# Node update between two gathers: h x W1 computed during the aggregation, W2 joined with the attention weights

## Chip, core and metric

The kernel runs on one core of a Trainium2 chip. The metric is the device time of one execution, in microseconds (us). TensorE, VectorE, ScalarE, GpSimd and SyncE (SP) each work through their own list of instructions and wait for one another by semaphores; in the profile they are PE, DVE, ACT, POOL and SP.

## What is computed

N = 6250 nodes with 256 features. A graph layer over 106250 weighted edges sorted by destination, then a second, attention-like graph layer whose result is the gate of four experts per node.

```python
# layer 1, x normalized to mean 0 and variance 1 per node
h   = relu(xn @ Wp.T + bp)                       # 6250 x 128
agg = sqrt(segment_sum(w[:, None] * (h**2)[src], dst))
x   = x + h @ W1.T + b1 + agg @ W2.T + b2        # W1, W2: 256 x 128
# layer 2, xn = layernorm(x)
f     = xn @ W_gat                               # 4 heads x 4
a_src = (f * att_src).sum(-1); a_dst = (f * att_dst).sum(-1)
# edge softmax of leaky_relu(a_src[src] + a_dst[dst]) per dst, over 131072 edges and one loop per node,
# weighted sum of f[src], layernorm, top 2 of 4 experts -> gates
x = x + sum_e gate_e * (gelu(xn @ mW1[e] + mb1[e]) @ mW2[e] + mb2[e])
```

## The kernel before

Nodes are padded to 49 tiles of 128 (NT), in 7 groups of 7 (NG, GT). x stays in SBUF in x_all (128 x 49 x 256); hT and aggT hold h and the aggregate with features on the partitions.

**First gather (aggregation).** The edges are 104 groups (GG) of 8 x 128. For each group GpSimd issues 8 indirect DMAs (gather_group, L452) that fetch rows of h squared from hp_tab into one of two slots of a ring; it goes on to group g when the matmuls of group g-2 are done (mm_done). VectorE builds one-hots (one_hots, L1038); TensorE multiplies (aggregate, L762) into one PSUM bank; VectorE adds the 128 columns to aggT (add_window, L1046). In the same loop VectorE sorts the keys of the second layer's edges. This is a list made by plan_steps: each step has one group and as much other work as an estimated BUDGET of 7 us holds: sorting stages, "turn" (TensorE transposes the keys, L770, VectorE copies them back, L1124), histograms, "bias" (add_bias, L1212: b1 + b2 added to x_all, 128 x 1792 at a time), positions and marks. The list has 86 steps, the rest of the 104 groups run in a loop. Order within a step: TensorE does the transposes or histogram matmuls, then aggregate(g); VectorE does one_hots(g), the other work, then add_window(g-1).

**Node update.** The marker agg_done (VectorE, L1267) starts it. It runs in groups of 7 tiles: GpSimd copies hT to h_now2 (copy_h, L480), ScalarE takes the square root of aggT (roots, L585), TensorE computes h x W1 + root x W2 per tile into PSUM (outputs, L824 and L825, 256 columns each), VectorE adds that to x_all (L1274) and computes statistics (L1277, L1281), ScalarE normalizes (L591, L595), TensorE transposes (turn, L835), ScalarE copies to xn2T (L603), TensorE multiplies by W_gat (L841), VectorE copies (L1292), TensorE transposes back (features, L849), and VectorE writes tab and adst: features and logits (L1298 to L1304). SP stores x, tab and adst; GpSimd scatters adst to the edges' table, one indirect DMA per tile (scatter_logits, L486), three groups behind.

**Second gather.** When all is stored, GpSimd issues 800 indirect DMAs of 128 rows (gather_chunk, L501), in chunks of 32. VectorE scans each chunk; ScalarE has an exponential per chunk between its work for the experts. TensorE computes the experts beside it (up, down). Before its first chunk VectorE prepares the bias table of the experts (L1332 to L1340, two SBUF inputs in half of them). Behind the gather come the carries between rows, the gates and the combination.

## Time and profile before

| | us |
|---|---|
| median of 3 runs | 2525.25 |
| lowest, highest | 2522.78, 2525.38 |
| profiled execution | 2522.39 |
| its span, first to last instruction | 2520.6 |
| GpSimd busy | 1729.4 |
| TensorE, VectorE, ScalarE busy | 1437.1, 1168.5, 349.6 |

The profile shows one execution. A group row gives the line, the engine, the operation, what is written and read, the count, then the busy time and the mean length in ns, and the idle time ahead of these instructions with what ended it; "issue" means that nothing in the profile was waited for. Records of pipelined matmuls overlap, so that their pace is read from start to start.

### The profile page before, as it was taken

The page shows a single profiled execution, that of the slowest core. Times are in us where ns is not written, and L with a number is a line of the kernel's source. Part 1 is how long each engine was busy: PE and PEld are TensorE (multiplying, and loading weights), DVE is VectorE, ACT ScalarE, POOL GpSimd, SP SyncE. Part 2 cuts the span into 40 slices and gives each one's busy share as a digit, 9 for nine tenths or more (in the row PEclk, how much of TensorE's full clock was granted, in tenths as well). Part 3 has the DMA queues.
Part 4 walks back from the last instruction along what each step waited for, and adds up shares of the span by engine and source line. Part 5 has one row for each costly group of instructions (what it writes and reads, how often), then busy time and mean ns, then how long its engine had stood idle before and what let it go on. Part 6 is the DMA issues. An engine that isn't in the chain of part 4 may idle for free.

```text
span 2520.6 us, 22712 instructions
## 1 busy us (share of the span) xinstructions
PE 1437.1 (57%) x6355; PEld 1026.0 (41%) x6355; DVE 1168.5 (46%) x3143; ACT 349.6 (14%) x531; POOL 1729.4 (69%) x1758
## 2 busy tenths in 40 slices
PE   4433443343544443333777999999967878776000
PEld 3332333333544442333544656565534544444000
DVE  7577576667889885222453121211212121211398
ACT  2200000000000000000342332323312221222000
POOL 1477777777777777777257777777777777777530
PEclk9756565565666666566898999999978989888555
DMA  8221111112222211111133222222222211222765
GB/s 215 60 90 46 48 48 48 48 49 58 55 54 55 61 53 45 52 52 51 42 81 111 48 52 45 51 45 51 45 51 52 45 22 45 51 45 52 211 225 210
DMA packets 144760, 174.61 MB, mean 69 GB/s; under 512 B 61166, under 2 KB 113656, under 8 KB 144563
## 3 DMA queue, kind: packets, MB, share of 16 engines
q0 software_dynamic: 55424, 65.19, 12.2%
q1 hardware_dynamic: 76327, 76.53, 9.7%
q10 hardware_dynamic: 12940, 32.09, 3.7%
q8 instruction: 28, 0.46, 0.1%
q14 instruction: 41, 0.34, 0.0%
HBM read 114.90 MB, written 59.31 MB: 69 GB/s over the span
## 4 chain that ended last, share of the span: by engine, by line
POOL 65%; issue 22%; DVE 5%; PE 5%; DMA 1%; SPq 1%; ACT 1%; DVEq 0%; POOLq 0%; ACTq 0%
POOL ring L452 33%; POOL big_h L501 30%; DVE big_x L1525 2%; PE ps L824 1%; PE ps L729 1%; PE ps L825 1%; PE ps L841 1%; SPq L319 1%; POOL big_h L521 0%; PE ps L835 0%; PE ps L719 0%; DMA big_h<-carry_tab 0%; POOL adst_edge L486 0%; ACT big_t L603 0%; DVE big_t L1009 0%
## 5 line engine op out<-in xcount | busy, mean ns | idle before, releaser
L452 POOL DMA_INDIRECT ring<-hp_tab,g_cols x832 | 842.7, 1013 | 270.6 <-issue 265.6
L501 POOL DMA_INDIRECT big_h<-src_tab,s_src x800 | 766.9, 959 | 243.8 <-issue 243.8
L762 PE MATMUL ps<-ring 128*128 128x128 f32 x1664 | 385.1, 425 | 674.1 <-issue 498.1
L762 PEld LDWEIGHTS ps<-ring 128*128 128x128 f32 x1664 | 359.5, 328 | 694.9 <-issue 664.9
L879 PE MATMUL ps<-big_t,big_x 128*128 (+1 forms) x896 | 382.2, 583 | 139.5 <-ACT big_x L628 120.4
L891 PE MATMUL ps<-big_x 128*112 128x256 f32 x1792 | 440.5, 389 | 10.0 <-ACT big_x L628 10.0
L1357 DVE TENSOR_TENSOR big_h<-big_h 128x128 f32<-128x128 f32 x25 | 7.6, 305 | 789.5 <-DMA big_h<-src_tab,s_src 789.5
L891 PEld LDWEIGHTS ps<-big_x 128*112 128x112 f32 x1792 | 304.2, 177 | 104.5 <-issue 21.4
L879 PEld LDWEIGHTS ps<-big_t,big_x 128*128 128x128 f32 x896 | 178.7, 205 | 311.0 <-issue 218.2
L1038 DVE TENSOR_SCALAR ring<-iota_row,g_cols 128x128 f32<-128x128 f32 x832 | 227.6, 366 | 5.4 <-PE ps L729 3.4
L585 ACT ACTIVATE hp_sb<-big_h 128x896 f32 (+1 forms) x7 | 6.7, 954 | 1145.9 <-DVE scrap L1267 1120.5
L1046 DVE TENSOR_TENSOR big_h<-big_h,ps 128x128 f32 x104 | 30.0, 288 | 279.0 <-PE ps L762 252.3
L628 ACT ACTIVATE big_x<-ps,b1m 128x448 f32<-128x448 f32 x224 | 134.1, 634 | 139.5 <-PE ps L879 138.6
L1140 DVE TENSOR_TENSOR big_t<-ps,big_t 128x2048 bf16<-128x2048 f32 x64 | 145.8, 2278 | 0.0
L645 ACT ACTIVATE ring<-ps 112x512 f32<-112x512 f32 x112 | 61.0, 601 | 292.7 <-PE ps L893 292.7
L1374 DVE TENSOR_TENSOR_SCAN big_h<-big_h,run 128x32 f32<-128x32 f32 x500 | 99.9, 287 | 0.9
L1143 DVE TENSOR_TENSOR big_t<-ps,big_t 128x1024 bf16<-128x1024 f32 x64 | 77.4, 1209 | 0.0
L893 PE MATMUL ps<-big_x,ones_bf 3*112 3x256 bf16 x224 | 70.0, 313 | 0.0
L521 POOL DMA_INDIRECT big_h<-rec_tab,e_idx x49 | 47.2, 964 | 29.7 <-DVE big_h L1390 15.1
L1105 DVE TENSOR_TENSOR big_t<-big_t 128x256 f32<-128x256 f32 x180 | 65.0, 422 | 1.2
L486 POOL DMA_INDIRECT adst_edge<-adst,st_idx x49 | 49.7, 1014 | 20.6 <-issue 13.4
L1525 DVE SCALAR_TENSOR_TENSOR big_x<-big_t,big_h,big_x 128x256 f32 (+1 forms) x148 | 61.6, 480 | 3.6 <-DVE big_x L1525 0.9
(285 smaller groups left out, 1088.6 us busy)
## 6 DMA issues: line engine op xcount, KB each, us to landing
y_tab<-ring ACTq DMA_DIRECT2D x14, 1792.0 KB, 7.7
big_t<-y_tab SPq DMA_DIRECT2D x9, 2048.0 KB, 10.1
ring<-hp_tab,g_cols POOLq DMA_INDIRECT x832
big_h<-src_tab,s_src POOLq DMA_INDIRECT x800
rec_tab<-big_h SPq DMA_DIRECT2D x25, 384.0 KB
big_x<-x SPq DMA_DIRECT2D x7, 896.0 KB, 11.6
x_tab<-big_x SPq DMA_DIRECT2D x7, 896.0 KB, 4.6
big_x<-x_tab SPq DMA_DIRECT2D x1, 6272.0 KB, 22.3
```

Of the source, the lines that this page charges most:

```text
L452: pool.indirect_dma_start(out=g_ring[:, g % 2, j, :], out_offset=None, in_=hp_tab, in_offset=bass.IndirectOffsetOnAxis(ap=srcT[:, g, j:j + ...
L501: pool.indirect_dma_start(out=rec_in[:, s, j, :], out_offset=None, in_=src_tab, in_offset=bass.IndirectOffsetOnAxis(ap=s_src[:, c * CH + j ...
L628: nc.scalar.activation(hid[:, e % 2, f, :], ps[:, f, 0:MB], ACT.Gelu, bias=b1m[:, e * FB + f:e * FB + f + 1]).then_inc(gelu_done, 1)
L762: mm = nc.tensor.matmul(ps[:, s, 0:P], g_ring[:, s, j, :], oh_ring[:, s, j, :], start=(j == 0), stop=(j == ET - 1))
L879: mm = nc.tensor.matmul(ps[:, f, 0:MB], w1m[:, e, k, f * P:(f + 1) * P], xn2T[:, k, bass.ds(b * MB, MB)], start=(k == 0), stop=(k == KD - 1))
L891: nc.tensor.matmul(at, hid[:, e % 2, f, q * MQ:(q + 1) * MQ], w2m[:, e, f, :], start=(f == 0), stop=False)
L893: nc.tensor.matmul(at, ones_bf[:, :], b2_parts[:, e, :], start=False, stop=True).then_inc(dn_mm, 1)
L1038: op = V.tensor_scalar(oh_ring[:, s, j, :], iota_row[:, :], at[0], at[1], ALU.is_equal, ALU.mult)
L1140: V.tensor_tensor(oh_lo[:, c % 2], bc(iota_ps.unsqueeze(1), [P, HIST_CH, P]), bc(lo_bf[:, cols].unsqueeze(2), [P, HIST_CH, P]), ALU.is_equ ...
L1143: V.tensor_tensor(oh_hi[:, c % 2], bc(iota_ps[:, 0:64].unsqueeze(1), [P, HIST_CH, 64]), bc(hi_bf[:, cols].unsqueeze(2), [P, HIST_CH, 64]), ...
L1374: op = V.tensor_tensor_scan(rec_out[:, s, :, n], dq[:, 0, :, h], vals[:, :, h, k], run[:, n:n + 1], ALU.mult, ALU.add)
L1525: ops.append(V.scalar_tensor_tensor(out=acc, in0=y_in[s][:, k, e, :], scalar=gate, in1=acc, op0=ALU.mult, op1=ALU.add))
```

## The change

- During the aggregation, for each pair of tiles (PAIRS = 25): TensorE computes h x W1 and, by a matmul with one row of ones, b1 + b2 (base_outputs); VectorE adds this to x_all (add_base). The pair is then transposed (turn_base), ScalarE copies it (keep_base), TensorE multiplies it by wext (base_features, 28 columns) and ScalarE puts that into feat (keep_base_features). wext holds W_gat less its column means and its products with att_src and att_dst; ahead of the first step VectorE makes it, and w2_sb gets 28 more columns, W2 x wext. The bias steps and the copies of h on GpSimd are gone.
- In the update, in 9 parts of 2 to 7 tiles (PARTS): square root, then per tile two matmuls with the root as weights, 256 columns and 28 columns; VectorE adds both results, computes the statistics and scales feat by 1/deviation. feat holds tab and adst. The features no longer go through the normalized, transposed x.
- The normalized, transposed x for the experts is made in 13 units of 4 tiles: ScalarE normalizes, TensorE transposes, VectorE copies to xn2T. TensorE and VectorE do that behind all parts, ScalarE does its first four units between parts.
- SP stores by parts, the features ahead of x; the expert weights wait for normalized units too. Some PSUM banks are other ones. Loops of the update are unrolled.

The core of the diff:

```diff
 RW = 24
+FW = RW + HEADS
+PAIRS = (NT + 1) // 2
+PARTS = [(0, 2), (2, 6), (6, 12), (12, 18), (18, 24), (24, 30), (30, 36), (36, 42), (42, 49)]
+UNIT = 4
+UNITS = (NT + UNIT - 1) // UNIT
...
-            with sp.Fori(0, NG) as g:
-                rows = bass.ds(g * GN, GN)
-                tiles = bass.ds(g * GT, GT)
-                sp.wait_ge(x2_rdy, g + 1)
-                sp.dma_start(x2_tab[rows, :].rearrange("(t p) d -> p t d", p=P), x_all[:, tiles, :]).then_inc(x2_out, 16)
-                sp.wait_ge(tab_rdy, g + 1)
-                sp.dma_start(src_tab[rows, :].rearrange("(t p) c -> p t c", p=P), tab[:, tiles, :]).then_inc(tab_out, 16)
-                sp.dma_start(adst_tab[rows, :].rearrange("(t p) c -> p t c", p=P), adst[:, tiles, :]).then_inc(tab_out, 16)
-            sp.wait_ge(x2_out, 16 * NG)
...
+            for n in range(len(PARTS)):
+                store_features(n)
+                if n < len(PARTS) - 2:
+                    store_x2(n)
+            for n in range(len(PARTS) - 2, len(PARTS)):
+                store_x2(n)
...
-            def copy_h(g):
-                after(pool, o_mm, g)
-                pool.tensor_copy(h_now2, hT[:, bass.ds(g * GN, GN)]).then_inc(h_cp, 1)
...
+            for n in range(len(PARTS)):
+                scatter_logits(n)
...
-            def roots(g):
...
+            def keep_base(n):
+                act.wait_ge(bs_tp, n + 1)
+                after(act, bf_mm, n)
+                w = min(2, NT - 2 * (n - 1)) if n else 1
+                nc.scalar.activation(bT[:, 0:w].rearrange("p t k n -> p (t k n)"), ps[:, 5, 0:w * D], ACT.Copy
...
+            for n in range(PAIRS + 1):
+                keep_base(n)
+                keep_base_features(n)
+            def roots(n):
+                lo, hi = PARTS[n]
+                if n >= 2:
+                    act.wait_ge(f_mm, (PARTS[n - 2][1] + 1) // 2)
+                nc.scalar.activation(roots_of[n % 2][:, 0:hi - lo, :].rearrange("p t n -> p (t n)"), aggT[:, lo * P:hi * P],
                                      ACT.Sqrt).then_inc(sq_done, 1)
-            def normalize(g):
...
-                act.wait_ge(ln_mv, 3 + g)
-                nc.scalar.activation(sd[:, :], mv[:, :, 1], ACT.Sqrt, bias=eps[:, :]).then_inc(ln_sd, 1)
-                act.wait_ge(ln_rs, g + 1)
-                after(act, t2_done, g)
-                for t in range(GT):
-                    op = nc.scalar.activation(xn[:, t, :], x_all[:, bass.ds(g * GT + t, 1), :].rearrange("p a d -> p (a d)"),
-                                              ACT.Identity, bias=nm[:, t:t + 1], scale=rs[:, t:t + 1])
-                op.then_inc(ln_xn, 1)
...
+            def deviations(n):
+                lo, hi = PARTS[n]
+                act.wait_ge(f_mv, n + 1)
+                nc.scalar.activation(sd[:, n % 2, 0:hi - lo], mv[:, n % 2, 0:hi - lo, 1], ACT.Sqrt, bias=eps[:, :]).then_inc(f_sd, 1)
+            def normalize(u):
+                act.wait_ge(tab_rdy, unit_needs(u) + 1)
+                after(act, t2_done, u - 3)
+                for t in range(u * UNIT, min(u * UNIT + UNIT, NT)):
+                    op = nc.scalar.activation(xn_u[:, u % 4, t % UNIT, :], x_all[:, t, :], ACT.Identity,
+                                              bias=nm[:, t:t + 1], scale=rs[:, t:t + 1])
+                op.then_inc(xn_rdy, 1)
             act.wait_ge(agg_done, 1)
             roots(0)
             roots(1)
...
-                keep_turned(g - 1)
-                normalize(g)
-            keep_turned(NG - 2)
-            normalize(NG - 1)
-            keep_turned(NG - 1)
+            unit = 0
+            for n in range(len(PARTS)):
+                deviations(n)
+                if n + 2 < len(PARTS):
+                    roots(n + 2)
+                while unit < 4 and unit_needs(unit) < n:
+                    normalize(unit)
+                    unit += 1
+            for u in range(unit, UNITS):
+                normalize(u)
...
+            for k in range(KD):
+                mm = nc.tensor.matmul(ps[:, 7, 0:HK], ones[:, :], wg_sb[:, k, :], start=(k == 0), stop=(k == KD - 1))
+            mm.then_inc(ws_mm, 1)
+            pe.wait_ge(hT_cp, NG)
...
+            def base_outputs(p):
+                if p == 0:
+                    pe.wait_ge(b_rdy, 1)
+                after(pe, bs_add, p)
+                for t in pair_tiles(p):
+                    at = ps[:, 4, (t % 2) * D:(t % 2 + 1) * D]
+                    nc.tensor.matmul(at, hT[:, t * P:(t + 1) * P], w1_sb[:, :], start=True, stop=False)
+                    mm = nc.tensor.matmul(at, ones[0:1, :], b12[:, 0, :], start=False, stop=True)
+                mm.then_inc(bs_mm, 1)
+            def turn_base(n):
+                after(pe, bs_add, n)
+                after(pe, bs_ev, n)
+                rows = [x_all[:, t, :] for t in pair_tiles(n - 1)] if n else [w2_sb[:, 0:D]]
+                for i, row in enumerate(rows):
+                    for k in range(KD):
+                        mm = nc.tensor.transpose(ps[:, 5, i * D + k * P:i * D + (k + 1) * P], row[:, k * P:(k + 1) * P],
+                                                 ident[:, :])
+                mm.then_inc(bs_tp, 1)
+            def base_features(n):
+                if n == 0:
+                    pe.wait_ge(wx_rdy, 1)
+                pe.wait_ge(bs_ev, n + 1)
+                after(pe, bf_ev, n)
+                for i in range(len(pair_tiles(n - 1)) if n else 1):
+                    for k in range(KD):
+                        mm = nc.tensor.matmul(ps[:, 6, i * FW:(i + 1) * FW], bT[:, i, k, :], wext[:, k, :],
+                                              start=(k == 0), stop=(k == KD - 1))
+                mm.then_inc(bf_mm, 1)
...
             turns = 0
             for g, step in enumerate(STEPS):
+                if g % 2 == 0:
+                    if g // 2 < PAIRS:
+                        base_outputs(g // 2)
+                    if g // 2 <= PAIRS:
...
-            def outputs(g, tiles):
-                if tiles[0] == 0:
-                    pe.wait_ge(sq_done, g + 1)
-                    pe.wait_ge(h_cp, g + 1)
-                    after(pe, x2_rdy, g)
-                for t in tiles:
-                    at = ps[:, t // 2, (t % 2) * D:(t % 2 + 1) * D]
-                    nc.tensor.matmul(at, h_now2[:, t * P:(t + 1) * P], w1_sb[:, :], start=True, stop=False)
-                    mm = nc.tensor.matmul(at, hp_sb[:, t, :], w2_sb[:, :], start=False, stop=True)
-                if tiles[-1] == GT - 1:
-                    mm.then_inc(o_mm, 1)
...
+            def outputs(n):
+                lo, hi = PARTS[n]
+                pe.wait_ge(sq_done, n + 1)
+                after(pe, fx_add, n - 1)
+                for t in range(lo, hi):
+                    if t % 2 == 0:
+                        after(pe, f_add, t // 2 - 3)
+                    r = roots_of[n % 2][:, t - lo, :]
+                    nc.tensor.matmul(ps[:, t // 2 % 4, (t % 2) * D:(t % 2 + 1) * D], r, w2_sb[:, 0:D], start=True, stop=True)
+                    mm = nc.tensor.matmul(ps[:, 4 + n % 2, (t - lo) * FW:(t - lo + 1) * FW], r, w2_sb[:, D:D + FW],
+                                          start=True, stop=True)
+                    if t % 2 or t == NT - 1:
+                        mm.then_inc(f_mm, 1)
...
+            def turn(u):
+                pe.wait_ge(xn_rdy, u + 1)
...
-                for h in range(2):
-                    for k in range(KD):
-                        mm = nc.tensor.matmul(ps[0:HK, 4 + h, 0:HN], wg_sb[:, k, :],
-                                              xn2T[:, k, bass.ds(g * GN + h * HN, HN)],
-                                              start=(k == 0), stop=(k == KD - 1))
-                mm.then_inc(g_mm, 1)
...
-            with pe.Fori(2, NG) as g:
-                outputs(g, range(3))
-                pe.wait_ge(feat_ev, g - 1)
-                outputs(g, range(3, 5))
-                features(g - 2)
-                outputs(g, range(5, GT))
-                turn(g - 1)
-            pe.wait_ge(feat_ev, NG - 1)
...
+            for n in range(len(PARTS)):
+                outputs(n)
+            for u in range(UNITS):
+                turn(u)
...
+            for i, at in enumerate((0, RW)):
+                step(V.tensor_tensor(product, per_head[:, :, :, 0:NE],
+                                     bc(att[:, i, :].rearrange("p (h e) -> p h e", e=NE).unsqueeze(1), [P, KD, HEADS, NE]),
+                                     ALU.mult))
+                step(V.tensor_reduce(wext[:, :, at:at + HEADS], product, AX.X, ALU.add))
+            V.memset(scrap[:, 3:4], 0.0).then_inc(wx_rdy, 1)
...
+            V.tensor_tensor(b12[:, 0, :], b12[:, 0, :], b12[:, 1, :], ALU.add).then_inc(b_rdy, 1)
+            def add_base(p):
+                lo, hi = 2 * p, min(2 * p + 2, NT)
+                dve.wait_ge(bs_mm, p + 1)
+                pair = x_all[:, lo:hi, :].rearrange("p t d -> p (t d)")
+                V.tensor_tensor(pair, pair, ps[:, 4, 0:(hi - lo) * D], ALU.add).then_inc(bs_add, 1)
...
-            def add_bias(g):
-                if g == 0:
-                    dve.wait_ge(bias_in, 32)
-                    step(V.tensor_tensor(b12[:, 0, :], b12[:, 0, :], b12[:, 1, :], ALU.add))
-                group = x_all[:, g * GT:(g + 1) * GT, :]
-                step(V.tensor_tensor(group, group, bc(b12[:, 0:1, :], [P, GT, D]), ALU.add))
...
+                if g % 2 and g // 2 < PAIRS:
+                    add_base(g // 2)
...
-            def add_outputs(g, loop):
-                dve.wait_ge(o_mm, g + 1)
...
-            def keep_features(g):
-                dve.wait_ge(g_mm, g + 1)
-                V.tensor_copy(featT.rearrange("p (b n) -> p b n", b=2), ps[0:HK, 4:6, 0:HN]).then_inc(feat_ev, 1)
-            def logits(g, loop):
-                dve.wait_ge(feat_tp, g + 1)
-                h = ps[:, 7, 384:384 + GT * HK].rearrange("p (t c) -> p t c", c=HK)
-                V.tensor_copy(tab[:, bass.ds(g * GT, GT), 4:RW].rearrange("p t (h k) -> p t h k", k=5)[:, :, :, 0:NE],
-                              h.rearrange("p t (h k) -> p t h k", k=NE))
-                loop.step(per, V.tensor_tensor(att_tmp[:, :, :], h, bc(att[:, 0:1, :], [P, GT, HK]), ALU.mult))
-                loop.step(per, V.tensor_reduce(tab[:, bass.ds(g * GT, GT), 0:HEADS],
-                                               att_tmp[:, :, :].rearrange("p t (h k) -> p t h k", k=NE), AX.X, ALU.add))
-                loop.step(per, V.tensor_tensor(att_tmp[:, :, :], h, bc(att[:, 1:2, :], [P, GT, HK]), ALU.mult))
-                V.tensor_reduce(adst[:, bass.ds(g * GT, GT), :],
...
+            def add_outputs(n):
+                lo, hi = PARTS[n]
+                after(dve, f_sd, n - 1)
+                for t in range(lo, hi, 2):
+                    dve.wait_ge(f_mm, t // 2 + 1)
+                    w = min(2, hi - t)
+                    pair = x_all[:, t:t + w, :].rearrange("p t d -> p (t d)")
+                    V.tensor_tensor(pair, pair, ps[:, t // 2 % 4, 0:w * D], ALU.add).then_inc(f_add, 1)
+                group = feat[:, lo:hi, :].rearrange("p t c -> p (t c)")
+                V.tensor_tensor(group, group, ps[:, 4 + n % 2, 0:(hi - lo) * FW], ALU.add).then_inc(fx_add, 1)
+                dve.wait_ge(f_add, (hi + 1) // 2)
+                step(*[V.bn_stats(st6[:, t - lo, :], x_all[:, t, :]) for t in range(lo, hi)])
+                for t in range(lo, hi):
+                    op = V.bn_aggr(mv[:, n % 2, t - lo, :], st6[:, t - lo, :])
+                op.then_inc(f_mv, 1)
+            def scale_features(n):
+                lo, hi = PARTS[n]
+                dve.wait_ge(f_sd, n + 1)
+                dve.wait_ge(fx_add, n + 1)
+                step(V.reciprocal(rs[:, lo:hi], sd[:, n % 2, 0:hi - lo]))
+                step(V.scalar_tensor_tensor(out=nm[:, lo:hi], in0=mv[:, n % 2, 0:hi - lo, 0], scalar=-1.0, in1=rs[:, lo:hi],
+                                            op0=ALU.mult, op1=ALU.mult),
+                     V.tensor_tensor(feat[:, lo:hi, :], feat[:, lo:hi, :], bc(rs[:, lo:hi].unsqueeze(2), [P, hi - lo, FW]),
+                                     ALU.mult))
+                V.memset(tab[:, lo:hi, HEADS:RW].rearrange("p t (h k) -> p t h k", k=5)[:, :, :, NE:NE + 1], 1.0
+                         ).then_inc(tab_rdy, 1)
+            add_outputs(0)
+            scale_features(0)
+            add_outputs(1)
+            for n in range(2, len(PARTS)):
+                add_outputs(n)
+                scale_features(n - 1)
+            scale_features(len(PARTS) - 1)
+            for u in range(UNITS):
+                dve.wait_ge(t2_done, u + 1)
+                lo, hi = u * UNIT * P, min(u * UNIT + UNIT, NT) * P
+                for k in range(KD):
+                    op = V.tensor_copy(xn2T[:, k, lo:hi], ps[:, (2 * u + 6 + k) % 8, 0:hi - lo])
+                op.then_inc(t2_ev, 1)
+            dve.wait_ge(x2_out, 16 * len(PARTS))
+            dve.wait_ge(xn_rdy, UNITS)
             step(V.tensor_copy(b2_part, b2m[:, :, :]))
             step(V.tensor_scalar(b2_parts, b2_part, ident[0:3, 0:1], None, ALU.mult),
```

## Rows read from the trace of the kernel before

**Rows 1.** The page: busy time by engine, and the chain that ended last.

```profile
PE 1437.1 (57%) x6355; PEld 1026.0 (41%) x6355; DVE 1168.5 (46%) x3143; ACT 349.6 (14%) x531; POOL 1729.4 (69%) x1758
...
POOL 65%; issue 22%; DVE 5%; PE 5%; DMA 1%; SPq 1%; ACT 1%; DVEq 0%; POOLq 0%; ACTq 0%
```

**Rows 2.** The page: groups of instructions.

```profile
L452 POOL DMA_INDIRECT ring<-hp_tab,g_cols x832 | 842.7, 1013 | 270.6 <-issue 265.6
L501 POOL DMA_INDIRECT big_h<-src_tab,s_src x800 | 766.9, 959 | 243.8 <-issue 243.8
...
L1046 DVE TENSOR_TENSOR big_h<-big_h,ps 128x128 f32 x104 | 30.0, 288 | 279.0 <-PE ps L762 252.3
```

**Rows 3.** Stretches by stage: length, busy time (count) by engine, granted clock, DMA.

```profile
93.80:1202.10 1108.30, 442.16 (x2790) 419.87 (x2790) 719.35 (x1569) 0.00 (x0) 842.65 (x832) 0.62 0.19 54
...
1210.20:1331.20 121.00, 86.08 (x399) 57.62 (x399) 61.17 (x183) 46.97 (x78) 57.26 (x58) 0.93 0.33 83
1331.20:2340.70 1009.50, 853.56 (x2912) 510.11 (x2912) 186.77 (x799) 265.98 (x409) 765.98 (x800) 0.92 0.21 48
```

**Rows 4.** Waits from 1210.2 to 1331.2: total us, times, longest.

```profile
POOL g_cols L480 <- PE ps L825: 42.5, 6, 12.7
...
PE ps L841 <- ACT big_t L603: 13.6, 7, 2.0
```

**Rows 5.** Timeline at 941 us: start, us, engine, line; GpSimd and VectorE.

```profile
941.04 2.02 DVE L1212 TENSOR_TENSOR big_x<-big_x,big_t 128x1792 f32<-128x1792 f32 x1
...
942.24 1.64 POOL L452 DMA_INDIRECT ring<-hp_tab,g_cols  x1 [0.30 <-issue]
944.18 0.95 POOL L452 DMA_INDIRECT ring<-hp_tab,g_cols  x1 [0.30 <-issue]
...
947.97 2.14 POOL L452 DMA_INDIRECT ring<-hp_tab,g_cols  x1 [0.30 <-issue]
```

**Rows 6.** Line L452 alone by stretch: length, GpSimd busy (count), clock, DMA.

```profile
940.00:980.00 40.00, 32.27 (x26) 0.54 0.15 43
```

**Rows 7.** Timeline at 1243 us, in the node update.

```profile
1243.35 2.02 DVE L1274 TENSOR_TENSOR big_x<-big_x,ps 128x1792 f32 x1 [0.41 <-PE ps L825]
...
1244.24 1.02 POOL L486 DMA_INDIRECT adst_edge<-adst,st_idx  x1 [0.15 <-issue]
...
1245.75 2.04 DVE L1277 BATCH_NORM_STATS2 st<-big_x 128x6 f32 x6
```

**Rows 8.** The line of the scatters: ns min/median/max.

```profile
L486 POOL DMA_INDIRECT adst_edge<-adst,st_idx x49: 966/970/1715, 1244.2 to 1328.6; - x49
```

**Rows 9.** Timeline at 1210 us, the start of the node update.

```profile
1210.14 0.06 DVE L1267 MEMSET scrap<- 128x1 f32 x1 [1.18 <-issue]
...
1211.34 1.09 PE L824 MATMUL ps<-w_sb,g_cols 128*128 128x256 f32 x2 [2.82 <-POOL g_cols L480]
...
1216.98 0.59 PE L825 MATMUL ps<-w_sb,hp_sb 128*128 128x256 f32 x2
...
1217.42 0.59 PE L824 MATMUL ps<-w_sb,g_cols 128*128 128x256 f32 x2
```

**Rows 10.** Groups by shape from 1210.2 to 1331.2.

```profile
L486 POOL DMA_INDIRECT adst_edge<-adst,st_idx x49 | 49.7, 1014 | 20.6 <-issue 13.4 <-DVE adst L1304 7.2
...
L835 PE MATMUL ps<-ident,ring 128*128 128x128 f32 x98 | 12.0, 274 | 1.6 <-DVE adst L1304 1.6
...
L595 ACT ACTIVATE ring<-big_x,nm,rs 128x256 f32 x35 | 17.7, 587 | 3.5 <-DVE nm L1287 3.5
```

**Rows 11.** Timeline at 277 us, aggregate of a group and GpSimd's slot.

```profile
277.64 3.76 PE L762 MATMUL ps<-ring 128*128 128x128 f32 x16 [5.12 <-issue]
...
286.23 1.02 POOL L452 DMA_INDIRECT ring<-hp_tab,g_cols  x1 [0.30 <-issue]
```

**Rows 12.** Stretches of TensorE alone: length, busy (count), granted clock, DMA.

```profile
1219.30:1221.50 2.20, 0.01 (x1) 1.00 0.00 0
1221.50:1225.00 3.50, 3.49 (x9) 0.53 0.68 230
```

212 lines of the change are left out of this document (93 added, 119 removed).

## Prediction, made before the changed kernel was run

> **What bounds the kernel now.** I read the page first: share of busy time by engine, and the chain that ended last [rows 1]. GpSimd is busy in 69% of the span and carries 65% of the chain; 22% more is "issue", time between its own instructions. The page's groups [rows 2] say with what: 832 indirect DMAs of the first gather (L452), 800 of the second (L501), and in both nearly all idle time ahead of them is "issue", 0.3 us each. Then I cut the span by stage [rows 3]. First gather: 1108.3 us, of which GpSimd is busy 842.7, the rest are its gaps. Second gather: 1009.5 us, the same picture. In neither does GpSimd wait for another engine. Between them lies the node update, 121.0 us from the marker that ends the aggregation at 1210.2 to the first DMA of the second gather at 1331.2. There GpSimd is busy 57 us only, mostly with the 49 scatters, and it waits 42.5 us for TensorE's groups of tiles before it copies the next h [rows 4]. So time is won in two ways only: a cheaper DMA in a gather, or a shorter update.
>
> **The first gather.** An undisturbed DMA takes 0.95 us and 0.30 of gap. Beside the bias additions (L1212: VectorE, 128x1792, both inputs in SBUF, 2.02 us) one takes 1.64 or 2.14 [rows 5]. From 940 to 980 us, where all seven additions lie, 26 DMAs take 32.3 us [rows 6]; at 0.95 they would take 24.7. The change drops these additions (b1+b2 comes in through a one-row matmul): **-7.6 us**. What replaces them on VectorE is 25 additions of a PSUM result to x_all, with one input in SBUF. The trace has that form: 128x1792 in 2.02 us, with a scatter of 1.02 us inside it [rows 7], where the median scatter takes 0.97 [rows 8]. Bounds 0 and 25 x 0.05 = 1.2 us; I take 0.
>
> The Trainium skill speaks against this term. SBUF — State Buffer, "Who interferes with whom", says that a tensor_tensor of VectorE with two SBUF inputs takes only the read side of what it shares with GpSimd, infers that writing DMA descriptors needs the write side, and so expects no slowing. By that rule the term would be 0 and the gain 7.6 us smaller. The trace disagrees: 1.64 and 2.14 us instead of 0.95 [rows 5].
>
> **What is added beside the first gather.** In each even step below 50 TensorE gets, ahead of aggregate, for 2 tiles hT x W1 and ones x bias, each a matmul of 256 columns in two instructions. Such a matmul takes 0.43 us from start to start at the higher clock [rows 9], 0.87 at half of it, which is what rules in this stage (0.62 granted [rows 3], a mean of the two levels 1.2 and 2.4 GHz). So 4 x 0.87 = 3.5 us, and four transposes of 0.12 [rows 10] or 0.24 us, 1 us: 4.5 us. In odd steps there are 4 narrow matmuls, 1 to 2 us. VectorE gets one addition: 0.29 us for 128 columns [rows 2] and 2.02 for 1792 [rows 7] give 0.29 + 384 x 1.04 ns = 0.69 us for 512, plus 1 to 2 us in which it waits for TensorE. ScalarE gets two copies; it is idle there. Queued behind all this: on TensorE the key transposes and aggregate(g), on VectorE key sorting and the next one-hots. Two covers hide it. TensorE stood idle 5.1 us ahead of the aggregate even in a step with a key transpose, waiting for gathered rows; and GpSimd needs aggregate(g) only for group g+2: matmuls from 277.64 end at 281.40, GpSimd takes the slot at 286.23, so 4.8 us are free [rows 11]. 4.5 us fits under the first, with the second behind it. Cost 0; with all cover gone 26 x 4.5 = 117 us. The setup (column mean, wext, W2 x wext) makes VectorE's first one-hots some 6 us late, while the first two groups (20 us) are still being gathered: 0. Moved PSUM banks and the shorter list of steps (82 instead of 86): 0. The aggregation ends at 1210.2 - 7.6 = 1202.6; call it t0.
>
> **The node update.** Gone from the path: GpSimd's copies of h, hT x W1, and ahead of the table 14 transposes, 8 feature matmuls, the feature copies and reductions of each group. What remains ahead of a scatter: square root, r x [W2, W2 x wext] (256 and 28 columns), additions, statistics, scaling. First part, 2 tiles: square root 0.6 (a 256-column pass of ScalarE is 0.59 [rows 10]); TensorE at the lower clock 2 x (0.87 + 0.4) = 2.6; VectorE 0.69 + 0.29 for the sums, statistics at 0.34 [rows 7] and merging, 2.0; deviation and four narrow operations of 0.2 to 0.3, 1.4: **first scatter at t0 + 6.6**. Then VectorE sets the pace. A part of 6 tiles: 3 x 0.69 + 0.33 + 6 x 0.34 + 0.7 (merging, waits) = 5.1, and scaling 0.9: 6.0 us. Six scatters take 6 x (0.97 + 0.30) = 7.65 us. But part 1 is scaled only after add_outputs(2), at 6.6 + 3.5 + 5.2 + 1.0 = 16.3. So GpSimd: 2 scatters to 9.2, idle to 16.3, 4 scatters to 21.4, part 2 at 22.3, then without a stop 43 x 1.275 = 54.8, to 77.1. As now, the b2 operations of VectorE (two SBUF inputs) slow a few: the 49 take 49.7 us [rows 10] where 49 x 0.97 is 47.5; +2.1. The nine scalings feat x rs have two SBUF inputs too, 9 x 0.33 = 3 us; at the rate of the bias (7.6 lost in 14.2) +1.6. With a_first (1.3) the second gather begins at **t0 + 82.1** instead of 121.0: **-38.9 us**.
>
> TensorE has to feed this. At the higher clock the wide matmul is 0.43; of a narrow one with 28 columns there is no row. Its two instructions load 128 columns of weights as a 128x128 transpose does, 98 in 12.0 us [rows 10], 0.12 each; 0.215 each, as for 256 columns, is the upper bound. I take 0.12: 0.67 us a tile, 33 us for 49, against VectorE's some 50. The upper bound gives 42, still under.
>
> **Behind it.** The transposes and 26 copies for xn2T, which lay inside the old loop, now run behind the features: 49 x 0.51 = 25 us on ScalarE, 26 x 0.7 = 18 on VectorE, done at about t0 + 71, beside the scatters. SP loads the expert weights behind x2_out and unit 8; the experts start at about t0 + 80, with the second gather, as now. TensorE is busy 853.6 of 1009.5 us there [rows 3] and GpSimd waits for nobody [rows 2], so they stay hidden. Unrolled, TensorE and VectorE read more instructions once, 0 to 2 us. From the first DMA of the second gather to the end: 0.
>
> **Sum.** -7.6 - 38.9 = -46.5. The profiled execution took 2522.4 us (span 2520.6); it becomes 2475.9, with a span of 2474.1. The median of the runs shown, 2525.25, is 2.9 above it: I forecast 2478.7.
>
> **Rivals.**
> - *TensorE feeds late.* Its work now comes in bursts between waits for PSUM. In the trace it stood still for 2.2 us and then ran 3.5 us at a granted clock of 0.53 [rows 12]. If that happens in every part, a tile costs 1.3 to 1.7 us, 49 of them 64 to 83; the last part is ready at t0 + 70 to 90, its scatters and the rest end at 83 to 102: 1 to 20 us worse, middle 2489. For it: the stops are real. Against: banks for four pairs keep stops short, and seven waits of up to 2.0 us for ScalarE [rows 4] left the stage's clock at 0.93 [rows 3]. The Trainium skill has the pattern (TensorE: Matmul & The Clock Gate, "HAM oscillation"): an engine that pauses for inputs again and again falls back to the lower clock each time.
> - *The slowed DMAs beside the bias additions have another cause*, and stay: then 2478.7 + 7.6 = 2486.3. The coincidence in [rows 5] speaks plainly against it. It is what the skill's rule above gives.
> - *The added work is not hidden* and the kernel gets slower. Place: even steps with a key transpose, where VectorE must sit out the new TensorE work before it can sort. Price: what an aggregate is late beyond the 4.8 us of slot slack, up to 26 times. It decides from 5.1 + 4.8 = 9.9 us of added work per step; at 11.7 the loss is 26 x 1.8 = 47 and the gain is gone; with no cover it is 117, and the time 2596. Against it: I count 4.5.
> - *The start of the update is quicker* (no idle between parts 0 and 2): 8 us better, 2471.
>
> **How the numbers follow.** As summed, 2470 to 2486: 63%. Late feeding, 2486 to 2500: 19%. Bias for nothing: 3%. Below 2470: 8%. Partly unhidden work, still faster: 2%. Slower than before, unhidden work: 5%. The range goes from 2465 (no idle, no slowing by the scalings or b2: 2478.7 - 8 - 1.6 - 2.1 = 2467, and instruction reads) to 2499, the end of late feeding. About 0.2% (5 us) is what a measurement of this kernel can tell from no change. Faster 0.94, same 0.01, slower 0.05.
>
> **What would show it.** In the profile after: no slowed DMAs of the first gather where the bias was added, that gather about 1100 us long and its idle time still all "issue"; some 82 us from the end marker to the first DMA of the second gather; in it GpSimd idle 7 us behind the second scatter and then hardly at all; VectorE at 6 us a part; granted clock above 0.9. The forecast is wrong if GpSimd waits for matmuls in the first gather, if scatters wait for features throughout, or if the second gather is longer than 1009 us.

## The result, and the profile after

| | before | after | forecast |
|---|---|---|---|
| median, us (4 runs each, same chip) | 2524.02 | 2463.14 | 2478.7 |
| lowest, highest | 2522.54, 2525.38 | 2462.70, 2464.80 | range 2465 to 2499 |
| profiled execution | 2522.4 | 2463.5 | 2475.9 |

The change takes 2.4% off: ratio 0.976, 95% interval 0.9743 to 0.9777. The direction was forecast, but the time lies 1.9 us below the range. The two profiled executions differ by 58.9 us where the sum said 46.5.

The page after: busy time by engine, the chain that ended last, and the groups that answer to [rows 1, 2]. The gather lines L452 and L501 are now L477 and L518.

```profile
PE 1526.9 (62%) x6750; PEld 1092.4 (44%) x6750; DVE 1174.5 (48%) x3188; ACT 357.9 (15%) x573; POOL 1703.4 (69%) x1750
...
POOL 67%; issue 22%; DVE 6%; PE 2%; SPq 1%; DMA 1%; DVEq 0%; ACT 0%; POOLq 0%; ACTq 0%
...
L477 POOL DMA_INDIRECT ring<-hp_tab,g_cols x832 | 824.3, 991 | 270.5 <-issue 265.6
L518 POOL DMA_INDIRECT big_h<-src_tab,s_src x800 | 766.1, 958 | 243.8 <-issue 243.8
```

Windows by stage of the kernel after, same columns as [rows 3]:

```profile
94.00:1192.00 1098.00, 562.26 (x3301) 496.13 (x3300) 726.28 (x1597) 20.73 (x52) 824.34 (x832) 0.63 0.20 54
1192.00:1273.68 81.68, 57.04 (x299) 49.47 (x300) 65.27 (x203) 34.56 (x69) 50.99 (x51) 0.81 0.57 141
1273.68:2282.00 1008.32, 855.33 (x2908) 510.87 (x2906) 186.97 (x799) 265.90 (x409) 765.18 (x799) 0.92 0.21 47
```

The stages add up as follows. The marker agg_done stood at 1210.14 [rows 9] and now stands at 1192.00: -18.1, where -7.6 was forecast. Marker to second gather: 121.0 [rows 3] became 81.7: -39.3, where -38.9 was forecast. From there to the end of the span: 1189.4 became 1188.0, -1.4, forecast 0. So the update came out as worked out, and nearly all of what is missing (10.5 of 12.4 us) lies in the first gather. There the gaps are the same as before, all "issue", but the same 832 DMAs are busy 842.7 - 824.3 = 18.4 us less.

**The update.** Timeline of the kernel after, from the marker to the first scatter (start, us, engine, line):

```profile
1192.00 0.06 DVE L1352 MEMSET scrap<- 128x1 f32 x1 [0.92 <-DVE big_h L1138]
1192.65 1.19 PE L911 MATMUL ps<-w_sb,g_cols 128*128 128x256 f32 x2 [2.02 <-ACT g_cols L626]
...
1193.92 1.20 PE L911 MATMUL ps<-w_sb,g_cols 128*128 128x256 f32 x2
...
1199.00 1.00 POOL L508 DMA_INDIRECT adst_edge<-feat,st_idx  x1 [15.06 <-DVE feat L1382]
...
1209.87 0.97 POOL L508 DMA_INDIRECT adst_edge<-feat,st_idx  x1 [8.58 <-DVE feat L1382]
...
1215.15 0.97 POOL L508 DMA_INDIRECT adst_edge<-feat,st_idx  x1 [0.49 <-DVE feat L1382]
...
1220.09 1.88 DVE L1363 TENSOR_TENSOR big_x<-big_x,ps 128x512 f32<-128x512 f32 x3
1220.58 0.70 PE L911 MATMUL ps<-w_sb,g_cols 128*128 128x256 f32 x2 [1.15 <-ACT g_cols L626]
1221.25 0.68 PE L911 MATMUL ps<-w_sb,g_cols 128*128 128x256 f32 x2
...
1225.36 1.88 DVE L1363 TENSOR_TENSOR big_x<-big_x,ps 128x512 f32<-128x512 f32 x3
```

First scatter at t0 + 7.0 (forecast 6.6), the second batch at + 17.9 (16.3), part 2 nearly without a stop, then GpSimd runs through. At the lower clock a tile costs TensorE 1.27 us (1192.65 to 1193.92, forecast 1.27), at the higher one 0.67 (1220.58 to 1221.25, forecast 0.67). It stops 1.15 us ahead of this part, and behind the stop its pace is the higher one. VectorE takes 5.27 us a part (1220.09 to 1225.36, forecast 6.0). That gains nothing, since six scatters take 7.65.

The end of the scatters, beside VectorE's b2 operations:

```profile
1263.68 1.94 POOL L508 DMA_INDIRECT adst_edge<-feat,st_idx  x1 [0.30 <-issue]
1265.92 1.71 POOL L508 DMA_INDIRECT adst_edge<-feat,st_idx  x1 [0.30 <-issue]
...
1269.20 1.60 POOL L508 DMA_INDIRECT adst_edge<-feat,st_idx  x1 [0.30 <-issue]
...
1273.68 0.97 POOL L518 DMA_INDIRECT big_h<-src_tab,s_src  x1 [0.30 <-issue]
```

These three cost 2.3 us over 0.97 each (forecast 2.1). The scalings, for which I had counted 1.6, cost nothing that shows.

**The first gather.** I sorted its 832 DMAs by length. In groups 79 to 81, where the bias was added, the time over 0.94 us each fell by 7.9 (forecast 7.6). In groups 0 to 78 before, 36 DMAs took 1.4 us or more, 28.8 us over the short ones; after, it is 21 with 18.1: -10.7. These are the "long DMAs" of what follows. The 123 DMAs between 1.0 and 1.2 us are as many as before. The long ones lie where VectorE sorts keys. Timelines, first three places of the kernel before:

```profile
288.08 2.13 DVE L1038 TENSOR_SCALAR ring<-iota_row,g_cols 128x128 f32<-128x128 f32 x8
...
290.05 2.18 POOL L452 DMA_INDIRECT ring<-hp_tab,g_cols  x1 [0.30 <-issue]
290.13 0.68 DVE L1111 TENSOR_TENSOR big_t<-big_t 128x512 f32<-128x512 f32 x1
290.73 0.68 DVE L1112 TENSOR_TENSOR big_t<-big_t 128x512 f32<-128x512 f32 x1
291.45 0.69 DVE L1111 TENSOR_TENSOR big_t<-big_t 128x512 f32<-128x512 f32 x1
...
298.51 0.68 DVE L1111 TENSOR_TENSOR big_t<-big_t 128x512 f32<-128x512 f32 x1
299.03 1.58 POOL L452 DMA_INDIRECT ring<-hp_tab,g_cols  x1 [0.31 <-issue]
299.11 0.68 DVE L1112 TENSOR_TENSOR big_t<-big_t 128x512 f32<-128x512 f32 x1
...
479.70 0.69 DVE L1111 TENSOR_TENSOR big_t<-big_t 128x512 f32<-128x512 f32 x1
479.81 1.40 POOL L452 DMA_INDIRECT ring<-hp_tab,g_cols  x1 [0.30 <-issue]
480.31 0.68 DVE L1112 TENSOR_TENSOR big_t<-big_t 128x512 f32<-128x512 f32 x1
```

and then after:

```profile
291.56 0.68 DVE L1123 TENSOR_TENSOR big_x<-big_x,ps 128x512 f32<-128x512 f32 x1
292.07 0.94 POOL L477 DMA_INDIRECT ring<-hp_tab,g_cols  x1 [0.30 <-issue]
292.15 0.69 DVE L1203 TENSOR_TENSOR big_t<-big_t 128x512 f32<-128x512 f32 x1
292.75 0.69 DVE L1204 TENSOR_TENSOR big_t<-big_t 128x512 f32<-128x512 f32 x1
...
427.82 2.14 DVE L1130 TENSOR_SCALAR ring<-iota_row,g_cols 128x128 f32<-128x128 f32 x8
...
429.80 2.18 POOL L477 DMA_INDIRECT ring<-hp_tab,g_cols  x1 [0.30 <-issue]
429.87 0.69 DVE L1203 TENSOR_TENSOR big_t<-big_t 128x512 f32<-128x512 f32 x1
```

A sorting step is a pair of tensor_tensors with two SBUF inputs, min then max, the second queued behind the first. (Some steps have four such operations of half the size instead.) In the first place the pair starts 0.08 us into a DMA, and the DMA ends 0.82 us behind the end of the *whole* pair: 290.73 + 0.68 + 0.82 = 292.23 = 290.05 + 2.18. In the second the pair is in course and its max starts 0.08 us into the DMA; the DMA ends 0.82 us behind the max: 299.11 + 0.68 + 0.82 = 300.61. In the third, behind a copy of a PSUM result (L1124), the DMA starts 0.11 us behind the min and is let in behind the *first* operation (479.70 + 0.69 + 0.82 = 481.21), although the max follows at once. Behind a hold the DMAs run in step with the pairs at 1.02 each.

The two places after differ in what stands ahead of the pair. Both pairs start 0.07 to 0.08 us into a DMA. At 292 the added addition of a PSUM result (add_base, L1123) stands between the one-hots and the pair, and the DMA takes 0.94. At 429 the pair follows directly on the one-hots, as at 290 before, and the DMA takes 2.18. The count of all such places stands behind e9.

The theory with which I went into the experiments was another (**phase**, "Theory P" below): the change moved VectorE's sorting against the gather's DMAs, and more runs of it happened to begin behind the point of a DMA at which it can be held. "Theory L" is that the bias additions alone were worth the whole 18.4 us, and that moving the sorting changes nothing. Neither stood.

### The profile page after: what moved, and what is told of

It is laid out like the page before. It is cut to its first block, busy times and chain, and to the rows that moved or that the text cites. A ratio compares the mean times of both kernels' runs of the same rounds, so it can differ in the third digit from the quotient of the medians.

```text
span 2461.7 us, 23452 instructions
## 1 busy us (share of the span) xinstructions
PE 1526.9 (62%) x6750; PEld 1092.4 (44%) x6750; DVE 1174.5 (48%) x3188; ACT 357.9 (15%) x573; POOL 1703.4 (69%) x1750
## 3 DMA queue, kind: packets, MB, share of 16 engines
q0 software_dynamic: 55424, 65.19, 12.4%
## 4 chain that ended last, share of the span: by engine, by line
POOL 67%; issue 22%; DVE 6%; PE 2%; SPq 1%; DMA 1%; DVEq 0%; ACT 0%; POOLq 0%; ACTq 0%
POOL ring L477 33%; POOL big_h L518 31%; DVE big_x L1596 2%; POOL adst_edge L508 2%; PE ps L767 1%; SPq L329 1%; PE ps L911 1%; POOL big_h L538 0%; DVE st L1040 0%; PE ps L757 0%; DMA big_h<-carry_tab 0%; DVE big_t L1076 0%; DVEq L1596 0%; DMA carry_tab<-big_h,carry_idx 0%; DVE ring L1067 0%
## 5 line engine op out<-in xcount | busy, mean ns | idle before, releaser
L477 POOL DMA_INDIRECT ring<-hp_tab,g_cols x832 | 824.3, 991 | 270.5 <-issue 265.6
L518 POOL DMA_INDIRECT big_h<-src_tab,s_src x800 | 766.1, 958 | 243.8 <-issue 243.8
L626 ACT ACTIVATE g_cols<-big_h 128x768 f32<-128x768 f32 (+3 forms) x9 | 6.8, 769 | 540.2 <-DVE scrap L1352 540.2
L508 POOL DMA_INDIRECT adst_edge<-feat,st_idx x49 | 50.0, 1020 | 38.1 <-DVE feat L1382 24.1
L604 ACT ACTIVATE big_t<-ps 128x512 f32<-128x512 f32 (+1 forms) x26 | 15.1, 581 | 333.9 <-PE ps L820 333.9
## 6 DMA issues: line engine op xcount, KB each, us to landing
big_x<-x_tab SPq DMA_DIRECT2D x1, 6272.0 KB, 21.9
```

Of the source, the lines that this page charges most:

```text
L477: pool.indirect_dma_start(out=g_ring[:, g % 2, j, :], out_offset=None, in_=hp_tab, in_offset=bass.IndirectOffsetOnAxis(ap=srcT[:, g, j:j + ...
L508: pool.indirect_dma_start(out=adst_edge, out_offset=bass.IndirectOffsetOnAxis(ap=st_idx[:, t:t + 1], axis=0), in_=adst[:, t, :], in_offset ...
L518: pool.indirect_dma_start(out=rec_in[:, s, j, :], out_offset=None, in_=src_tab, in_offset=bass.IndirectOffsetOnAxis(ap=s_src[:, c * CH + j ...
```

## The experiments

All times are single executions beside the kernel before, unless a ratio is given. Kernels that are identical up to the marker show how steady this stage is: the gather was busy 824.3, 828.9 and 827.1 us in the kernel after, e6 and e8. So a difference of under 5 us there is not read, and the 10.7 us above may as well be 6.

**e1: the kernel before without the bias additions** (b1 + b2 is left out).

```diff
-                step(V.tensor_tensor(group, group, bc(b12[:, 0:1, :], [P, GT, D]), ALU.add))
```

> Kernel before with the seven bias additions left out (b1+b2 is not added to x; the list of steps is the same). Theory of the prediction: GpSimd's busy time in the first gather falls by 7.6 us, from 842.7 to about 835, and nothing else moves: 2516.5. Theory P (phase: what else was won in the first gather comes from where VectorE's sorting falls against GpSimd's DMAs, which the added base work shifted): the same, -7.6 and no more, since the bias steps come behind the sorting. Theory L (the removal of the bias is worth the whole 18.4 us): 824, and 2505.5.

Gather busy 836.2 (-6.5), with 37 long DMAs in groups 0 to 78 where there were 36; time 2517.08, the kernel before 2526.62. The bias term is real and of the forecast size, and it is not the rest.

**e2: the kernel after without the work for pairs of tiles beside the gather** (h x W1, the biases and their part of the features are left out; GpSimd sets feat to zero ahead of the gather).

```diff
                 if g % 2 == 0:
-                    if g // 2 < PAIRS:
-                        base_outputs(g // 2)
-                    if g // 2 <= PAIRS:
-                        turn_base(g // 2)
+                    if g == 0:
+                        turn_base(0)
...
-                if g % 2 and g // 2 < PAIRS:
-                    add_base(g // 2)
```

> Kernel after without the work for pairs of tiles beside the first gather: no h x W1, no bias row, no add_base, no transposes and base features of x (h x W1 + b1 + b2 and its share of the features are missing in the output; only the setup and W2 x wext stay). Theory P: with VectorE's sorting back at its old times the long holds come back, GpSimd busy 835 instead of 824.3 in the first gather, about 2474. Theory L (the base work costs nothing and moves nothing): 824 and 2463.5. If the base work cost anything that I did not see, this one is faster than after: under 2460.

Gather busy 837.2, as in e1, with 37 long DMAs (31.0 us over the short ones); time 2474.68. Leaving the added work out makes the kernel 11.5 us *slower* than 2463.14: the marker comes 13.9 us later, and the update is 3.0 us shorter (78.7), which was not looked into. So the added work is more than hidden: the missing 10.7 us come with it, not with fewer copies, other banks or the shorter list of steps.

**e3 and e4: the kernel before with VectorE's sorting a little later**, k = 3 and k = 6 one-element memsets in each step.

```diff
+                for _ in range(k):
+                    step(V.memset(scrap[:, 2:3], 0.0))
                 for kind, a, b in todo:
```

> Kernel before with three one-element memsets, each waited for (some 0.3 us), between the one-hots and the sorting work of every step on VectorE. 26 us of work more on VectorE, none on GpSimd. Theory P: the start of each sorting run moves by 0.3 us against GpSimd's cadence; most runs started just ahead of the moment at which a DMA reads its offsets, so fewer are held long: GpSimd busy falls from 842.7 by 5 to 15 us and the time with it, to 2508 to 2518. Theory L: GpSimd never waits for VectorE, so nothing changes: 842.7, 2523.

> The same with six memsets (some 0.6 us). A pair of sorting operations starts 0.61 us apart, so theory P expects this shift to land about where no shift is: GpSimd busy 838 to 845, 2519 to 2525, clearly above the run with three. Theory L: 842.7, 2523, equal to the run with three. A load theory (more VectorE work makes it late) expects it slower than before by more than the run with three.

The gather's line in the two kernels, e3 and then e4:

```profile
L452 POOL DMA_INDIRECT ring<-hp_tab,g_cols x832 | 818.7, 984 | 270.9 <-issue 266.1 <-DMA hp_tab<-hp_sb 4.8
```

```profile
L452 POOL DMA_INDIRECT ring<-hp_tab,g_cols x832 | 820.8, 987 | 271.3 <-issue 266.3 <-DMA hp_tab<-hp_sb 4.9
```

Adding 0.33 us of useless work to each step makes the kernel faster by 27 us (2499.20 against 2526.62; 23.2 against the profiled execution of the kernel before), and the gather's busy time falls by 24.0. Only 3 long DMAs are left of 36. The size is above the 5 to 15 that I expected. By phase e4 should have returned to 838 or more by a period of one operation (0.61 us), and it did not: 820.8, 2501.49, 2 long DMAs. The edit does two things at once: it delays the sorting, and it puts another operation between the one-hots and the sorting.

**e9: the same with 12 memsets**, about one whole pair of 1.30 us, to try whether the pair is the period.

> The kernel before with twelve one-element memsets ahead of the sorting work of each step (about 1.3 us of delay; the runs with 3 and 6 of them, 0.33 and 0.66 us, took 24 and 22 us off the gather's busy time of 842.7). By the phase theory in its refined form (the gather's DMAs are held to the end of a pair of VectorE operations of 1.3 us) a delay of about one whole pair comes back to where the kernel before stands: most of the gain goes, the gather's busy time is 830 to 843, with more than 15 DMAs of 1.4 us or more, and the time 2511 to 2526. The rival (any delay spreads the sorting work away from the gather's DMAs, the longer the better) says 815 to 822 and 2495 to 2502, with at most 5 such DMAs.

Busy 826.5, time 2510.68, 13 long DMAs, twelve of which take 1.42 to 1.46 us. That misses both expectations: a third of e3's gain goes, not most of it, and yet longer delay is plainly not better. No period of phase is found, in e4 or here.

What the traces of all runs have in common is another thing. 36 steps of the first gather begin their sorting behind the one-hots. Counted by what stands directly ahead of the sorting (steps; long DMAs beside it; time over 0.94 us of all DMAs beside it, us):

| kernel | directly behind the one-hots | something else between |
|---|---|---|
| before | 36; 34; 41.9 | |
| e2 | 36; 34; 42.3 | |
| after | 18; 16; 21.0 | 18 (add_base); 3; 9.6 |
| e6 | 18; 18; 21.9 | 18 (add_base); 6; 10.9 |
| e3 | | 36 (memsets); 1; 18.9 |
| e4 | | 36 (memsets); 1; 20.8 |
| e9 | | 36 (memsets); 11; 23.7 |
| e7 | | 36 (memsets); 0; 20.5 |

A step costs 1.2 us in the left column and 0.5 to 0.7 in the right one (e1, e8 and e10 are alike; e5 has 1.35 in the left one). The change puts add_base into the 18 odd ones: 18 x (1.17 - 0.53) = 11.4 us, which is the missing term within what this stage's unsteadiness lets one tell. The moment alone does not do it: over the twelve kernels with whole pairs, 62 pairs start 0.07 to 0.09 us into a DMA; the 27 directly behind the one-hots hold it, the 35 behind anything else do not. Whether the length of the delay counts for something in the right column (18.9, 20.8 and 23.7 for 0.33, 0.66 and 1.3 us) can't be told, as these differ by less than 5 us. The twelve DMAs of 1.42 to 1.46 us in e9 all end 0.82 us behind the first operation of a pair; none is held over both. Why it takes the one-hots directly ahead is open: no run leaves them out or changes their form.

**e11: the kernel before with a wait between min and max**, in the steps that sort with pairs. Steps of four operations (128x256, L1105) were left as they are.

```diff
-                        step(V.tensor_tensor(w[:, 0], v[:, 0], v[:, 1], ALU.min),
-                             V.tensor_tensor(w[:, 1], v[:, 0], v[:, 1], ALU.max))
+                        step(V.tensor_tensor(w[:, 0], v[:, 0], v[:, 1], ALU.min))
+                        step(V.tensor_tensor(w[:, 1], v[:, 0], v[:, 1], ALU.max))
```

> The kernel before with a wait of VectorE between the two tensor_tensors (min, then max) of each sorting step, so that the second one isn't queued behind the first: the same work, each pair some 0.1 us longer. Pair theory (a DMA of the gather is held while VectorE's operations run without a gap between them): with a gap the hold ends with the first operation, so beside sorting no gather DMA takes over 0.12 + 0.69 + 0.82 = 1.63 us, where the kernel before has ones of 2.18, and the gather's busy time falls from 842.7 to 815 to 830. Rival 1 (the hold comes from the two operations' load, gap or none): still DMAs of 2.1 to 2.3 us, and busy within 5 us of 842.7. Rival 2 (only the phase counts and this edit shifts it): busy falls as well, but DMAs between 1.7 and 2.3 us remain beside sorting.

Timeline of e11, a step of four operations at 146 us and a pair at 370 us:

```profile
146.59 3.68 DVE L1105 TENSOR_TENSOR big_t<-big_t 128x256 f32<-128x256 f32 x10
146.77 2.06 POOL L452 DMA_INDIRECT ring<-hp_tab,g_cols  x1 [0.30 <-issue]
...
370.08 1.58 POOL L452 DMA_INDIRECT ring<-hp_tab,g_cols  x1 [0.30 <-issue]
370.16 0.68 DVE L1111 TENSOR_TENSOR big_t<-big_t 128x512 f32<-128x512 f32 x1
370.88 0.69 DVE L1112 TENSOR_TENSOR big_t<-big_t 128x512 f32<-128x512 f32 x1
371.61 0.69 DVE L1111 TENSOR_TENSOR big_t<-big_t 128x512 f32<-128x512 f32 x1
371.97 1.15 POOL L452 DMA_INDIRECT ring<-hp_tab,g_cols  x1 [0.30 <-issue]
```

A gap of 0.04 us between the two operations is enough to let the DMA in: the pair starts 0.08 us into the DMA, directly behind the one-hots, as at 290 us in the kernel before, and the DMA ends 0.82 us behind the *first* operation (370.16 + 0.68 + 0.82 = 371.66 = 370.08 + 1.58). There are two such DMAs in e11, 1.58 and 1.57 us; before there are five, all of 2.17 or 2.18. That answers rival 1, also by the busy time, 9.1 us under the kernel before. Beside the 25 steps with pairs the long DMAs fall from 24 to 2; the 11 unsplit steps of four are the control, and keep their 10, of up to 2.06 us. That no DMA from 230 to 900 us takes 1.65 or more (before, 9 do) doesn't speak against rival 2 by itself, as e3, e4, e7 and e9 have none either; the two DMAs at the same moment do. So directly behind the one-hots a hold goes on over what follows without a gap. It is no general rule: at 479 us in the kernel before a DMA gets in between min and max with no gap at all, and over the twelve kernels 284 of 285 DMAs do that which start 0.05 to 0.53 us behind the min of a pair that doesn't stand directly behind the one-hots. The busy time of 833.6 (time 2512.62) is 3.6 us above the band that I had named, since a DMA in step with the split pairs takes 1.15, not 1.02 (time over 0.94 in the DMAs of 1.0 to 1.2 us: 24.3 us, before 16.1).

**e5: the kernel after with the matmuls of the base outputs issued twice.**

```diff
-                    nc.tensor.matmul(at, hT[:, t * P:(t + 1) * P], w1_sb[:, :], start=True, stop=False)
-                    mm = nc.tensor.matmul(at, ones[0:1, :], b12[:, 0, :], start=False, stop=True)
+                    for _ in range(2):
+                        nc.tensor.matmul(at, hT[:, t * P:(t + 1) * P], w1_sb[:, :], start=True, stop=False)
+                        mm = nc.tensor.matmul(at, ones[0:1, :], b12[:, 0, :], start=False, stop=True)
```

> The changed kernel with the matmul pair of the base outputs issued twice (the second overwrites the first: the same outputs, only more TensorE work in every even step, 4 columns pairs, about 3.5 us). The prediction says that the added work is free as long as it stays under the 9.9 us counted as the point from which it decides: the gather's idle stays where it is (265 to 266 us of issue before its DMAs) and the time within 2 us of the changed kernel's 2463, the marker of the first gather's end at 1190 to 1194 us. The rival, that the added work is not covered, says 40 even steps x 3.5 = up to 140 us slower.

TensorE's groups for that work in the kernel after, and then in e5:

```profile
L809 PE MATMUL ps<-w_sb,big_h 128*128 128x256 f32 x98 | 43.5, 537 | 2.0 <-DVE big_t L1116 2.0
L810 PE MATMUL ps<-big_t,ones 1*128 1x256 f32 x98 | 43.3, 529 | 0.0
```

```profile
L811 PE MATMUL ps<-big_t,ones 1*128 1x256 f32 x196 | 81.0, 498 | 0.0
L810 PE MATMUL ps<-w_sb,big_h 128*128 128x256 f32 x196 | 79.6, 494 | 2.1 <-DVE big_t L1117 2.1
L477 POOL DMA_INDIRECT ring<-hp_tab,g_cols x832 | 828.9, 996 | 270.5 <-issue 265.5 <-DMA hp_tab<-hp_sb 5.0
```

TensorE has 73.8 us more to do in this stage, and no DMA of the gather waits for it: the idle time stays 270.5, of which 265.5 "issue". The gather is busy 4.6 us more than in the kernel after, within what identical programs show there; the update is 2.1 us shorter (79.6), and the time is 2464.56, 1.4 above the kernel after. The slack that the forecast counted as cover is there, and twice the added matmuls stay within it.

**e6: the kernel after with the features of a part scaled at once.**

```diff
-            add_outputs(0)
-            scale_features(0)
-            add_outputs(1)
-            for n in range(2, len(PARTS)):
+            for n in range(len(PARTS)):
                 add_outputs(n)
-                scale_features(n - 1)
-            scale_features(len(PARTS) - 1)
+                scale_features(n)
```

> The changed kernel with the features of part n scaled right behind the output additions of part n, instead of behind those of part n + 1. In the changed kernel the last batches of the second table's rows wait for VectorE's last scaling, and the gather starts at 1273.7 us, 81.7 us behind the marker. By the chain theory (VectorE's order sets each part's hand-over) the second gather starts 3 to 5.3 us earlier, at about one part's cadence, and the time is about 2458 to 2460.5. By the rival (GpSimd's 49 scatters at their own pace set the stretch, back to back from 1215 us on) nothing changes but the head of it: within 1 us of 2463.

The waits of the scatters for features, and the start of the second gather:

```profile
1203.72 1.00 POOL L508 DMA_INDIRECT adst_edge<-feat,st_idx  x1 [15.06 <-DVE feat L1382]
...
1208.56 0.97 POOL L508 DMA_INDIRECT adst_edge<-feat,st_idx  x1 [2.55 <-DVE feat L1382]
...
1271.71 1.69 POOL L518 DMA_INDIRECT big_h<-src_tab,s_src  x1 [0.31 <-issue]
```

The stop behind the second scatter falls from 8.58 to 2.55 us. With the marker at 1196.71 the second gather starts at t0 + 75.0 instead of 81.7, above the 3 to 5.3 expected. My reason for it (the last parts wait for the scaling) was wrong: 6.0 of the 6.7 us are the second part, the stop that the forecast had placed. The time, 2462.16, shows only 1 us of it and lies where the rival had it, since the first gather took 828.9 here instead of 824.3, with the same program up to the marker.

**e8: the kernel after with parts of six tiles from the start.**

```diff
-PARTS = [(0, 2), (2, 6), (6, 12), (12, 18), (18, 24), (24, 30), (30, 36), (36, 42), (42, 49)]
+PARTS = [(0, 6), (6, 12), (12, 18), (18, 24), (24, 30), (30, 36), (36, 42), (42, 49)]
```

> The changed kernel with the first part of six tiles instead of two and four (parts of 6, 6, 6 ...). By my reading of the update the first scatter comes later, 7.0 + about 3.5 us behind the marker, but the second batch's stop of 8.6 us goes, and the scatters' pace sets the rest: the second gather starts within 1.5 us of 81.7 us behind the marker, and the time within 1.5 us of 2463. The rival, that the small first parts carry the gain of the early start, says 4 to 5 us slower: 2467 to 2468.

First scatter at t0 + 14.4, not 10.5 as I expected: six tiles at the lower clock take TensorE 7.6 us by the 1.27 above. Second gather at t0 + 82.5 (1194.33 to 1276.79), 0.8 later than in the kernel after. So in that order the small first parts are worth under 1 us. The total of 2467.63 would speak for the rival, but the places of its 4.2 us over the profiled execution of the kernel after don't: 2.3 lie ahead of the marker, where the program is the same, 0.8 in the update and 1.1 behind it.

**e7: the kernel after with e3's three memsets**, and **e10: e7 and e6 together**, the version for which the experiments speak.

> The changed kernel with three one-element memsets on VectorE ahead of the sorting work of each step (about 0.33 us of delay, 0.3 us of work). By the phase theory the long holds (21 DMAs of 1.4 us or more, 18 us over the short ones) go as they went in the kernel before with the same delay, and the gather's busy time falls from 824.3 to 808 to 815 us: the time is 2448 to 2455. By the rival (VectorE's added load alone sets how many DMAs are held) the gather's busy time stays within 2 us of 824 or rises: 2462 to 2466.

> The changed kernel with both edits that helped it alone: features scaled at once (the run with it alone had the second gather 75.0 us behind the marker instead of 81.7) and three memsets ahead of each step's sorting (alone: marker at 1183.8 instead of 1192.0). If the two are separate terms, as my account has it (one in the first gather, the other in the update), they add up: marker at 1183 to 1188, second gather 75 to 76 us later, 1189 us behind it, time 2447 to 2454. Rival, that they share one cause or that the gain in one stage is given back in the next: 2456 to 2462.

e7: gather busy 814.5, as expected, 4 long DMAs instead of 21; time 2456.77, 1.8 above the band. The gain is there in the new kernel too, smaller, as add_base had taken half of it already: 18 of the 36 steps were left to win. e10, windows by stage:

```profile
94.50:1185.57 1091.07, 560.74 (x3301) 497.56 (x3300) 745.19 (x1843) 20.73 (x52) 815.31 (x832) 0.65 0.21 55
1185.57:1260.35 74.78, 55.39 (x294) 49.13 (x294) 60.67 (x198) 34.35 (x68) 48.70 (x50) 0.84 0.60 145
```

Gather busy 815.3 and 74.8 us of update: the two terms add up. The median of 4 runs is 2451.74 us (2450.37 to 2453.22), ratio to the kernel before 0.9711, interval 0.9694 to 0.9727; that is 11.4 us under the kernel after. In its profiled execution the marker comes 6.4 us earlier than in the kernel after and the update is 6.9 shorter, but from the second gather to the end it takes 1191.1 us where that took 1188.0: 3 us are given back there, and why was not tried.

## Why the prediction was wrong, step by step

- **First gather, bias additions (-7.6): right.** 7.9 us less in those groups, and 6.5 us less busy time in e1. By what the Trainium skill infers for the writing of descriptors (SBUF — State Buffer, "Who interferes with whom") these additions would cost GpSimd nothing and e1 would have changed nothing; e1 disagrees. The same section also says that a VectorE instruction with two SBUF inputs contends with a GpSimd instruction that reads SBUF. An indirect DMA does read its offsets there (g_cols in the rows above), which the prediction left out; e1 agrees with that sentence, but no run shows by itself that it is this read that waits.
- **"Cost 0" for what is added beside the first gather: this step failed.** That nothing waits for the added work was right (e5: 73.8 us more work, no wait). But I asked only what could make the gather wait, not what the added operations do to the holds by where they stand. The rows of the bias already showed that operations of VectorE with two SBUF inputs lengthen a DMA, and the sorting has 396 of them. The term measured -10.7 us, and -6 to -8 by e6 and e8, which are the same program up to there; removing the added work makes the gather 12.9 us busier (e2). The cause is not the load but the place: add_base separates the one-hots from the sorting in 18 of 36 steps. My range had nothing for it below: its low end of 2465 took in the update's mishaps and gains only. In the kernel before, an operation in all 36 places gave -16 to -24 us (e3, e4, e9).
- **The median, 2.9 above the profiled execution: no ground for it.** Of the four runs before the median is 1.6 above, of those after 0.3 below (2463.14 beside 2463.46). Without this term the sum would have been 2475.9 and the low end of the range 2.9 lower, so that the measured time would just have been inside; the failed step above would have been the same.
- **Update, 121.0 to 82.1: right**, measured 81.7. The parts cancel a little: the start and second part 1.6 us later than forecast, scalings 1.6 less. Late feeding did not happen: TensorE's stops of up to 1.3 us between parts left its pace at 0.67 us a tile. I had said that the stage's clock would be above 0.9; it was 0.81: granted 0.50 in the first 10 us (1.27 us a tile), 0.99 in the next 30, 0.83 and 0.82 in the 28 after that, and 0.62 in the last 13.7, where TensorE was busy 4.6 us.
- **Narrow matmul, 0.12 each: right.** The pace of 0.67 a tile contains it.
- **"The start of the update is quicker": did not happen** in the change, but it is there to be had, as I had placed it behind the second scatter (e6: 6.7 us; I had priced it at 8).
- **From the second gather to the end, 0:** -1.4. Not looked into: e5, e6 and e8, in which nothing differs there, lie between 1188.7 and 1189.1, so about 1 us of it is scatter.
